# Row maxima moved behind the last transform, late statistics moved into the attention images, and a longer statistics chain cut into six parts

## The chip, the cores and the metric

The kernel runs on one core of one Trainium2 chip. The metric is the device time of one execution in microseconds. The engines named below are TensorE (PE, matmuls), VectorE (DVE), ScalarE (ACT), GpSimd (POOL) and SyncE (SP, which issues the DMAs).

## The reference, cut to what matters

The input is a batch of 32 images, 64 channels, 28 x 28. Four blocks follow each other, each on a group norm of the running x, each added to x: a convolution with mixed expert weights, a quantised convolution, a two-dimensional DCT, and attention with four heads.

```
x = x + _L0_conv_ref(_gn(x), ...)
x = x + _L1_conv_ref(_gn(x), ...)
x = x + _L2_conv_ref(_gn(x))
x = x + _L3_conv_ref(_gn(x), ...)

# _L2_conv_ref
y = jnp.einsum('bchw,vw->bchv', x, Wx)
out = jnp.einsum('bchv,kh->bckv', y, Wy)

# _L3_conv_ref (it normalises its input once more)
xn = ((xg - mean) * jax.lax.rsqrt(var + EPS)).reshape(B, C, H, W)
qkv = (xs @ w_proj.T + b_proj).reshape(B, H * W, N_HEADS, 3 * D_K)
attn = jnp.einsum('bihk,bjhk->bijh', q, k) * D_K ** 0.5
attn = jax.nn.softmax(attn, axis=2)
h = jnp.einsum('bjhk,bijh->bihk', v, attn)
h = h @ w_out.T + b_out
h = h * jax.nn.sigmoid(h)
h = h + xs
```

## The kernel before, in words

Two images lie on the 128 partitions as one pair, 16 pairs (`NP`) in all, and x stays on the chip. The engines run instruction lists written out by hand, and semaphores tie them together; each engine does its list strictly in order.

**The third block (DCT).** Four steps for each pair, `step2(k, q)` for k = 0 to 3, are pipelined over pairs. ScalarE copies between them. Step 3 is the last transform of a pair, and VectorE's `add2(q)` adds its result (banks 6 and 7) to x, then takes the pair's statistics with `stats(q)` (two bn_stats and a bn_aggr). On TensorE, `step2(3, q)` waits until the addition of pair q - 1 is done.

**Row maxima.** The softmax of an image needs the maximum of each row of its scores before its scores are exponentiated. TensorE computes these in 25 units of 128 rows an image (`NM`), each in two chunks (one bank each), and VectorE reduces each chunk (`take_max`). The units run 10 (`AHEAD`) and a full image ahead. The first four units use banks 0 to 3, and the dictionary `EARLY_MAX` says after which pass of the transform's pipeline they stand. Unit 2 waits until VectorE has reduced unit 0, unit 3 until it has reduced unit 1. Later chunks turn through banks 5 to 7, so a chunk waits for the reduction of the chunk three before it. Units 6 and 10 have a q and a k product between their chunks (`LATE_PRODUCTS`). After the last unit of an image VectorE joins the two chunks' maxima (`join_max`), TensorE transposes them and `split_max` writes their negatives, which SyncE stores and loads back beside the queries. The first scores of the image wait for that.

**The fourth block (attention).** `l3(s)` runs for 32 images s, in 28 steps u each. In a step TensorE computes scores, a unit of maxima for a later image (no unit in steps 0, 4 and 22), and in every second step the weighing of the values. ScalarE does the exponentials. Odd images also have a q and a k product at steps 2 and 4, even ones a v product at step 4 and an output product at step 22. `split_max` of the next image stands at step 18, and `reciprocals` of the softmax's sums at step 6, behind a DMA (`spread`) that SyncE issues after all the transfers of the image before.

**Statistics for the attention's input.** The group norm of pairs 6 to 15 in front of the fourth block is worked out by VectorE in small operations on 128 x 10 numbers, and the fourth block's own group norm from that. The parts are `group_front` (the sums to a variance, 7 operations), a square root on ScalarE (`roots`, with a table load before and one after it), `group_back` (5 operations), the scaling (3), a second front, a second root, a second back, and `affine` (6). "3b" names the first norm, "4b" the second. GpSimd's `tokens` uses the result for pair 6 first in image 8, behind the v product and the division for image 7.

Of the kernel before, what the change touches and what calls it, by code (L numbers as in the profile page):

```python
# [66 lines left out]
def build(nc, x_in, params, w0_in, w1_in, out, q_dram, k_dram, neg_dram):  # L67
    ctx = ExitStack()
    with ctx:
# [328 lines left out]

        EARLY_MAX = {16: (0,), 17: (1, 2), 18: (3,)}
        EARLY_CHUNKS = 8  # L400
# [290 lines left out]
        def _(act):  # L691
# [191 lines left out]
            def l3(s):  # L883
                for what in ring(s):
# [13 lines left out]
                    else:  # L898
# [9 lines left out]
                        if what == 18 and s == 2:  # L908
                            roots("3b")
                        if what == 18 and s == 4:  # L910
                            roots("4b")
# [385 lines left out]
        def _(dve):  # L1297
# [257 lines left out]


            def add2(q):

                dve.wait_ge(s_t2[3], q + 1)
                for b, (t0, t1) in enumerate(((0, 4), (4, NT))):  # L1560
                    xc = xp(q).rearrange("p (k v) -> p v k", v=W)[:, 4 * t0:4 * t1, :]
                    v.tensor_tensor(xc, xc, ps[:, 6 + b, 0:(t1 - t0) * TT].rearrange("p (v k) -> p v k", k=H),
                                    ALU.add).then_inc(s_v2, 1)
                dve.wait_ge(s_v2, 2 * (q + 1))
                stats(q)

            def second_front(name, again):

                span = STATS[name]
                n = slice(*span)  # L1570
                v.scalar_tensor_tensor(mv_scaled[:, n, 0], dev[:, n], 0.5, grstd[:, n], ALU.mult, ALU.mult)
                link(v.tensor_tensor(mv_scaled[:, n, 1], grstd[:, n], grstd[:, n], ALU.mult))
                link(v.tensor_tensor(mv_scaled[:, n, 1], mv_scaled[:, n, 1], mv[:, n, 1], ALU.mult))
                group_front(again, mv_scaled, shift3)

# [22 lines left out]
            for p in range(NP + 3):  # L1598
# [4 lines left out]
                if p == 10:  # L1603
                    group_back("3a", grstd)
                    second_front("3a", "4a")
                if p == 11:
# [47 lines left out]
            def l3(s):  # L1654
                for u in range(NU):
# [4 lines left out]
                    if u == U_MT and s + 1 < B:  # L1660
                        split_max(s + 1)
                    if u == 14 and s == 2:
                        group_front("3b", mv, gmean)
                    if u == 14 and s == 4:
                        group_back("3b", grstd)
                        second_front("3b", "4b")
                    if u == 14 and s == 6:
                        group_back("4b", scale3)
                        affine("4b")
                    if u == U_RECIP and s >= 1:  # L1670
# [93 lines left out]
```

## Time and profile before

| | us |
|---|---|
| median of 3 runs | 1494.92 (1491.91 to 1499.92) |
| the profiled execution | 1497.84 |
| its span, first to last instruction | 1496.0 |
| TensorE busy | 1385.8 (93%) |
| VectorE busy | 1142.4 (76%) |
| ScalarE busy | 1053.1 (70%) |
| mean granted TensorE clock | 0.979 of full |

Busy time of an engine is not its need: an engine that waits in the middle of its list holds up all that stands behind. Where the text speaks of a time such as 431.37, it is microseconds from the start of the span. The fourth block's image 0 runs from about 474 to about 505.

### The profile page before, as it was taken

The numbers are of one execution on the slowest core, as the hardware profiler recorded it, in microseconds if no ns is written. First come the engines' busy times: TensorE is split into PE (matmuls) and PEld (weight loads), VectorE is DVE, ScalarE is ACT, GpSimd is POOL, SyncE is SP. The second block draws the span as 40 slices with busy tenths as digits, with TensorE's granted clock in tenths as the row PEclk, the third lists the DMA queues.
The fourth block names the chain that finished last, engine by engine and source line by source line (L and its number), as shares of the span: only waits on it lengthen the run. The fifth ranks groups of instructions, "written<-read, shape, count | busy, mean of one in ns | idle before, by whom it ended". The sixth has DMA issues, their size and how long they took to land.

```text
span 1496.0 us, 53539 instructions
## 1 busy us (share of the span) xinstructions
PE 1385.8 (93%) x23330; PEld 788.7 (53%) x23330; DVE 1142.4 (76%) x2461; ACT 1053.1 (70%) x1468; POOL 408.9 (27%) x300
## 2 busy tenths in 40 slices
PE   2999899999979999898999999999999999999996
PEld 1556466668853545454545455455554545545552
DVE  7778465556878888787879788888887888878863
ACT  3654477766632787777777777777777777877886
POOL 1410111101413215142251523505233151523110
PEclk9999999999987999999999999999999999999998
DMA  9000777750044173534637355372543636346322
GB/s 220 19 2 7 129 125 126 125 89 2 6 104 110 8 119 39 97 60 77 119 21 131 46 91 107 32 132 28 109 79 58 129 14 129 57 80 118 24 21 29
DMA packets 59266, 112.86 MB, mean 75 GB/s; under 512 B 20600, under 2 KB 45432, under 8 KB 58904
## 3 DMA queue, kind: packets, MB, share of 16 engines
q1 hardware_dynamic: 59032, 109.44, 44.3%
q8 instruction: 183, 3.00, 0.8%
q14 instruction: 51, 0.42, 0.1%
HBM read 54.23 MB, written 26.10 MB: 54 GB/s over the span
## 4 chain that ended last, share of the span: by engine, by line
PE 40%; DVE 21%; issue 14%; DMA 12%; SPq 7%; ACT 4%; POOL 2%; ACTq 0%; POOLq 0%; DVEq 0%
PE ps L1111 16%; DVE arena L1595 14%; DMA arena<-arena 7%; PE ps L1190 7%; PE ps L1016 6%; PE ps L989 4%; SPq L461 3%; ACT arena L904 2%; DMA k_dram<-arena 2%; PE ps L1034 2%; PE ps L1084 2%; PE ps L1170 2%; DVE bn L1310 1%; SPq L425 1%; POOL arena L652 1%
## 5 line engine op out<-in xcount | busy, mean ns | idle before, releaser
L1595 DVE TENSOR_REDUCE arena<-ps 128x1 f32<-128x392 f32 x1600 | 810.8, 559 | 156.8 <-PE ps L1111 156.4
L904 ACT ACTIVATE arena<-ps 112x784 f32<-112x784 f32 x896 | 698.2, 825 | 190.8 <-PE ps L1111 188.3
L1111 PE MATMUL ps<-arena 112*32 112x392 bf16 (+2 forms) x13312 | 696.2, 334 | 37.8 <-DVE arena L1595 17.9
L1111 PEld LDWEIGHTS ps<-arena 112*32 112x32 bf16 (+2 forms) x13312 | 358.0, 95 | 431.1 <-issue 117.9
L1190 PE MATMUL ps<-arena 112*32 112x392 f32 x3584 | 378.9, 493 | 0.3 <-ACT arena L904 0.3
L652 POOL TENSOR_TENSOR arena<-arena 128x784 f32<-128x784 f32 x31 | 57.9, 1869 | 561.5 <-DMA arena<-arena 561.5
L1016 PE MATMUL ps<-arena 96*64 96x392 f16 x1536 | 146.8, 334 | 8.8 <-ACT arena L783 8.4
L783 ACT ACTIVATE arena<-ps,arena 128x784 int16<-128x784 f32 x128 | 115.6, 912 | 48.9 <-PE ps L1016 46.3
L1190 PEld LDWEIGHTS ps<-arena 112*32 112x32 f32 x3584 | 114.6, 110 | 39.1 <-ACT arena L904 1.0
L1016 PEld LDWEIGHTS ps<-arena 96*64 96x64 f16 x1536 | 84.0, 110 | 60.6 <-ACT arena L783 21.5
L1517 DVE TENSOR_SCALAR arena<-arena 128x784 f16<-128x784 int16 x128 | 55.7, 435 | 78.2 <-ACT arena L783 76.6
L989 PE MATMUL ps<-arena 64*64 64x392 f32 x1152 | 104.3, 504 | 5.0 <-ACT arena L729 5.0
L591 POOL TENSOR_TENSOR arena<-arena 128x784 f16<-128x784 f32 x16 | 26.0, 1624 | 196.8 <-ACT arena L758 196.8
L989 PEld LDWEIGHTS ps<-arena 64*64 64x64 f32 x1152 | 53.5, 136 | 42.5 <-issue 13.6
L1310 DVE BATCH_NORM_STATS2 bn<-x 128x6 f32<-128x392 f32 x128 | 66.3, 560 | 6.0 <-DMA x<-x_in 4.0
L1084 PE MATMUL ps<-par,arena 112*128 112x112 f32 x448 | 56.8, 280 | 1.7 <-ACT arena L809 1.6
L1084 PEld LDWEIGHTS ps<-par,arena 112*128 112x128 f32 x448 | 53.8, 196 | 4.3 <-issue 2.8
L1034 PE MATMUL ps<-arena 128*64 128x392 f16 x512 | 55.2, 329 | 0.0
L630 POOL TENSOR_TENSOR arena<-arena 128x784 bf16<-128x784 f32 x32 | 54.2, 1693 | 2.6
L626 POOL TENSOR_TENSOR arena<-arena 128x784 f32<-128x784 f32 x32 | 54.0, 1688 | 2.6
L1111 PE MATMUL ps<-arena,par 128*32 128x392 f32 x512 | 52.8, 509 | 1.9
L624 POOL CAST arena<-arena 128x784 bf16<-128x784 f32 x32 | 26.8, 837 | 85.7 <-ACT arena L845 54.9
(130 smaller groups left out, 951.7 us busy)
## 6 DMA issues: line engine op xcount, KB each, us to landing
arena<-arena SPq DMA_DIRECT2D x256, 84.2 KB, 2.8
arena<-q_dram SPq DMA_DIRECT2D x64, 294.0 KB, 4.8
arena<-k_dram SPq DMA_DIRECT2D x64, 294.0 KB, 4.6
q_dram<-arena SPq DMA_DIRECT2D x48, 196.0 KB, 6.7
k_dram<-arena SPq DMA_DIRECT2D x48, 196.0 KB, 4.1
x<-x_in SPq DMA_DIRECT2D x8, 784.0 KB, 21.0
out<-x SPq DMA_DIRECT2D x16, 392.0 KB, 5.2
arena<-arena SPq DMA_DIRECT2D x124, 49.0 KB, 6.0
```

What stands on the lines that cost most here:

```text
L652: nc.gpsimd.tensor_tensor(a, a, den[:, :], ALU.mult).then_inc(s_head, 1)
L783: nc.scalar.activation(halves(whole[u % 4]), two(2 * (u % 2)), ACT.Copy, scale=ratio[:, u % NG:u % NG + 1]).then_inc(s_round, 1)
L904: nc.scalar.activation(probs[w % 2][:, 2 * pair:2 * pair + 2, :], two(2 * place, rows=slice(0, TT)), ACT.Exp).then_inc(s_taken, 1)
L989: last = nc.tensor.matmul(ps[to:to + C, 3 + 2 * (p % 2) + c, 0:CH], tap_w[p % 2][rows, tap, :], rhs, start=(tap == 0), stop=(tap == 8))
L1016: last = nc.tensor.matmul(ps[at:at + C, 2 * (u % 2) + c, 0:CH], w1[:, g, y, at:at + C], rhs, start=(y == 0), stop=(y == 2), tile_position= ...
L1034: last = nc.tensor.matmul(ps[im * C:(im + 1) * C, bank + c, 0:CH], sdiag[:, half, g, :], quant[2 * (p % 2) + im][:, g, c * CH:(c + 1) * CH ...
L1084: last = nc.tensor.matmul(ps[:, bank, n * TT:(n + 1) * TT], src, P("dct", TT), start=True, stop=True)
L1111: last = nc.tensor.matmul(to[at:end, :], stationary[:, at:end], moving, start=start, stop=stop, tile_position=(0, at))
L1190: last = nc.tensor.matmul(ps[32 * h:32 * h + 32, BANK_ACC, 0:CH], vs[s % 4][:, jt, h, :], probs[w % 2][:, h, :], start=(jt == 0), stop=(jt ...
L1310: last = v.bn_stats(bn4[:, p % 4, c, :], halves(xp(p))[:, c, :])
L1517: v.tensor_scalar(quant[2 * (p % 2) + u // NG][:, u % NG, :], whole[u % 4][:, :], QN, QP, ALU.max, ALU.min).then_inc(s_quant, 1)
L1595: v.tensor_reduce(mx[img % 2][:, c, unit:unit + 1], ps[:, max_bank(n), 0:CH], AX.X, ALU.max).then_inc(s_mf, 1)
```

## The change

Units 2 and 3 of the first row maxima both stand behind the last transform on TensorE. The statistics of pairs 13, 14 and 15 leave the transform's loop on VectorE and are taken in image 0, behind steps 18, 21 and 24. The norm chain of pairs 6 to 15 stood in images 2, 4 and 6 (step 14); now it stands in images 2, 3, 4, 5 and 7 (step 14) and image 8 (step 2). ScalarE's second root moves from image 4 to image 5, step 18 in both.

```diff
-        EARLY_MAX = {16: (0,), 17: (1, 2), 18: (3,)}
+        EARLY_MAX = {16: (0,), 17: (1,), 18: (2, 3)}
...
-                        if what == 18 and s == 4:
+                        if what == 18 and s == 5:
                             roots("4b")
...
+            LATE_STATS = 13
+
             def add2(q):
...
-                dve.wait_ge(s_v2, 2 * (q + 1))
-                stats(q)
-
-            def second_front(name, again):
-
-                span = STATS[name]
-                n = slice(*span)
+                if q < LATE_STATS:
+                    dve.wait_ge(s_v2, 2 * (q + 1))
+                    stats(q)
+
+            def scaled(name):
+
+                n = slice(*STATS[name])
                 v.scalar_tensor_tensor(mv_scaled[:, n, 0], dev[:, n], 0.5, grstd[:, n], ALU.mult, ALU.mult)
...
-                group_front(again, mv_scaled, shift3)
...
+                    if s == 0 and u in (18, 21, 24):
+                        p = LATE_STATS + (u - 18) // 3
+                        dve.wait_ge(s_v2, 2 * (p + 1))
+                        stats(p)
                     if u == 14 and s == 2:
                         group_front("3b", mv, gmean)
+                    if u == 14 and s == 3:
+                        group_back("3b", grstd)
                     if u == 14 and s == 4:
-                        group_back("3b", grstd)
-                        second_front("3b", "4b")
-                    if u == 14 and s == 6:
+                        scaled("3b")
+                    if u == 14 and s == 5:
+                        group_front("4b", mv_scaled, shift3)
+                    if u == 14 and s == 7:
                         group_back("4b", scale3)
+                    if u == 2 and s == 8:
                         affine("4b")
```

TensorE's list at the end of the third block, as a difference. L1084 are the DCT matmuls (the last row with x7 is the last transform), L1111 the chunks of the row maxima (8 to a unit) and, with `par`, the products.

```order
 L1081 MATMUL ps<-par,arena 112x128 x7
 L1084 MATMUL ps<-par,arena 128x112 x7
-L1111 MATMUL ps<-arena 32x392 x16
+L1111 MATMUL ps<-arena 32x392 x8
 L1084 MATMUL ps<-par,arena 128x112 x7
-L1111 MATMUL ps<-arena 32x392 x28
+L1111 MATMUL ps<-arena 32x392 x36
 L1111 MATMUL ps<-arena,par 32x392 x4
 L1111 MATMUL ps<-arena 32x392 x4
```

Unit 2 (8 matmuls) has moved from ahead of the last transform to behind it.

VectorE's list in the same place, first before. L1562 are the additions to x of pairs 14 and 15, L1310 and L1312 the statistics, L1595 the reductions of the maxima, L1629 the joining.

```order
-L1562 TENSOR_TENSOR x<-x,ps 128x16x28
-L1562 TENSOR_TENSOR x<-x,ps 128x12x28
-L1310 BN_STATS bn<-x 128x6 x2
-L1312 BN_AGGR mv<-bn 128x2
-L1595 TENSOR_REDUCE arena<-ps 128x1 x4
-L1562 TENSOR_TENSOR x<-x,ps 128x16x28
-L1562 TENSOR_TENSOR x<-x,ps 128x12x28
-L1310 BN_STATS bn<-x 128x6 x2
-L1312 BN_AGGR mv<-bn 128x2
-L1595 TENSOR_REDUCE arena<-ps 128x1 x46
```

And the same of the changed kernel, where the line numbers are those of its own file:

```order
+L1564 TENSOR_TENSOR x<-x,ps 128x16x28
+L1564 TENSOR_TENSOR x<-x,ps 128x12x28
+L1596 TENSOR_REDUCE arena<-ps 128x1 x4
+L1564 TENSOR_TENSOR x<-x,ps 128x16x28
+L1564 TENSOR_TENSOR x<-x,ps 128x12x28
+L1596 TENSOR_REDUCE arena<-ps 128x1 x46
```

The reductions now follow the additions directly. The three statistics are found again in image 0, behind the two operations of `split_max` (L1640, L1641):

```order
+L1640 TENSOR_SCALAR arena<-ps 25x128
+L1641 SCALAR_TENSOR_TENSOR arena<-ps,arena 25x128
+L1310 BN_STATS bn<-x 128x6 x2
+L1312 BN_AGGR mv<-bn 128x2
+L1596 TENSOR_REDUCE arena<-ps 128x1 x6
+L1310 BN_STATS bn<-x 128x6 x2
+L1312 BN_AGGR mv<-bn 128x2
+L1596 TENSOR_REDUCE arena<-ps 128x1 x4
+L1310 BN_STATS bn<-x 128x6 x2
+L1312 BN_AGGR mv<-bn 128x2
+L1596 TENSOR_REDUCE arena<-ps 128x1 x16
```

Before, 26 reductions stood there in one row.

## Rows read from the trace of the kernel before

**Rows 1.** The page: the span, and the busy time of each engine.
```profile
span 1496.0 us, 53539 instructions
...
PE 1385.8 (93%) x23330; PEld 788.7 (53%) x23330; DVE 1142.4 (76%) x2461; ACT 1053.1 (70%) x1468; POOL 408.9 (27%) x300
```

**Rows 2.** Timeline of VectorE, 418 to 470: start, length, engine, line, operation, [idle before].
```profile
429.68 1.66 DVE L1562 TENSOR_TENSOR x<-x,ps 128x448 f32<-128x448 f32 x2 [0.72 <-PE ps L1084]
431.37 1.04 DVE L1310 BATCH_NORM_STATS2 bn<-x 128x6 f32<-128x392 f32 x2
...
432.68 1.98 DVE L1595 TENSOR_REDUCE arena<-ps 128x1 f32<-128x392 f32 x4
437.70 1.65 DVE L1562 TENSOR_TENSOR x<-x,ps 128x448 f32<-128x448 f32 x2 [3.04 <-PE ps L1084]
...
440.69 4.35 DVE L1595 TENSOR_REDUCE arena<-ps 128x1 f32<-128x392 f32 x9
...
451.61 13.33 DVE L1595 TENSOR_REDUCE arena<-ps 128x1 f32<-128x392 f32 x28 [0.22 <-PE ps L1111]
```

**Rows 3.** Timeline of TensorE, 426 to 470.
```profile
427.78 1.79 PE L1084 MATMUL ps<-par,arena 112*128 112x112 f32 x14
...
433.77 0.63 PE L1111 MATMUL ps<-arena 112*32 112x392 bf16 x8 [3.76 <-DVE arena L1595]
...
441.88 2.32 PE L1111 MATMUL ps<-arena 112*32 112x392 bf16 x20 [3.44 <-DVE arena L1595]
```

**Rows 4.** Timeline of VectorE in image 0, 494 to 504.8.
```profile
496.83 3.02 DVE L1595 TENSOR_REDUCE arena<-ps 128x1 f32<-128x392 f32 x6
...
500.94 4.01 DVE L1595 TENSOR_REDUCE arena<-ps 128x1 f32<-128x392 f32 x8 [0.26 <-PE ps L1111]
```

**Rows 5.** Waits of TensorE in image 2: total, times, longest.
```profile
PE ps L1111 <- ACT arena L904: 2.3, 2, 1.7
PE ps L1135 <- DVE arena L1595: 0.7, 1, 0.7
```

**Rows 6.** Waits of TensorE in image 4.
```profile
PE ps L1135 <- DVE arena L1595: 2.3, 1, 2.3
```

**Rows 7.** Waits of TensorE in image 6.
```profile
PE ps L1135 <- DVE arena L1595: 2.0, 1, 2.0
PE ps L1111 <- DVE arena L1595: 1.6, 1, 1.6
```

**Rows 8.** Timeline of VectorE in image 4, 617 to 622.5.
```profile
618.01 0.20 DVE L1334 RECIPROCAL tmp<-root 128x10 f32<-128x10 f32 x1
...
619.11 0.17 DVE L1571 SCALAR_TENSOR_TENSOR mv_scaled<-dev,grstd 128x10 f32<-128x10 f32 x1
...
619.61 0.17 DVE L1321 STREAM_SHUFFLE swapped<-mv_scaled 128x20 f32<-128x20 f32 x1
...
620.67 1.98 DVE L1595 TENSOR_REDUCE arena<-ps 128x1 f32<-128x392 f32 x4
```

**Rows 9.** Timeline of VectorE in image 6, 685 to 692.
```profile
687.42 0.20 DVE L1334 RECIPROCAL tmp<-root 128x10 f32<-128x10 f32 x1
...
689.75 1.98 DVE L1595 TENSOR_REDUCE arena<-ps 128x1 f32<-128x392 f32 x4
```

**Rows 10.** Busy time by stretch, with the granted clock (PEclk), in three stretches.
```profile
434.00:447.70 13.70, 10.26 (x82) 5.16 (x74) 8.65 (x18) 0.43 (x1) 0.00 (x0) 0.50 0.01 1
...
457.90:478.40 20.50, 20.19 (x189) 6.01 (x193) 19.25 (x42) 2.50 (x4) 1.71 (x2) 0.50 0.67 152
...
621.80:625.20 3.40, 3.40 (x37) 1.25 (x32) 2.27 (x6) 1.33 (x2) 2.09 (x2) 0.50 0.07 9
```

**Rows 11.** Timeline of SyncE's queue, 660 to 681 (images 5 and 6).
```profile
661.26 0.26 SPq L474 DMA_DIRECT2D neg_dram<-arena  x1
...
674.70 0.60 SPq L502 DMA_DIRECT2D arena<-arena  x1
```

**Rows 12.** Line L1644 (the reciprocals): VectorE's idle time before it.
```profile
  DMA arena<-arena: 25.5, 11
```

More of the change, by code:

```diff
@@ L1604, in _ @@
                     group_back("3a", grstd)
-                    second_front("3a", "4a")
+                    scaled("3a")
+                    group_front("4a", mv_scaled, shift3)
                 if p == 11:
```

## The prediction

> **What bounds the kernel now.** I read the page first. TensorE is busy for 93% of the span, VectorE for 76%, and the profiled execution's span is 1496.0 us [rows 1]. That share says nothing yet about the three places that the diff touches, so I went to the order of events there.
>
> First place, the end of the last transform. On VectorE [rows 2] the addition of pair 14 starts at 429.68, its statistics at 431.37, and the first row maximum at 432.68: statistics cost 432.68 - 431.37 = 1.31 us each. Then four maxima, and VectorE idles 3.04 us until the addition of pair 15 at 437.70. TensorE [rows 3] shows why. Behind unit 1 it stands 3.76 us, from 430.0 to 433.77, because the next thing in its order is unit 2, which waits for the maxima of unit 0, and these stand behind the statistics of pair 14. Only after unit 2 comes the last transform. Then unit 4 waits until 441.88, for maxima that stand behind the addition and the statistics of pair 15. From 440.69 on VectorE is the pace: 28 maxima in 13.33 us without a gap, 0.476 us each [rows 2].
>
> Second place, the images. In image 0 six maxima take 3.02 us, and eight take 4.01 us after 0.26 us of idle time [rows 4]: 0.50 us a maximum against the 0.476 of the unbroken row. VectorE is so nearly full that it can hardly catch up. What it is given there, TensorE waits for.
>
> Third place, the statistics chains of pairs 6 to 15. The waits of TensorE on the maxima are 0.7 us in image 2, 2.3 us in image 4 and 2.0 us in image 6 [rows 5, 6, 7], each once, at the maximum behind the chain. Image 4 shows the lengths [rows 8]: back part 619.11 - 618.01 = 1.10 us, scaling 619.61 - 619.11 = 0.50, front part 620.67 - 619.61 = 1.06, in all 2.66. Image 6 has a back part and the affine part, 689.75 - 687.42 = 2.33 us [rows 9], so affine is 2.33 - 1.10 = 1.23. Image 2 has a front part alone, 1.06. The wait is the chain less 0.36 (1.06 to 0.7; 2.66 to 2.3; 2.33 to 2.0): the banks hold about 0.36 us of lead.
>
> **The change part by part.**
>
> A, end of the last transform. In the new order the transform stands ahead of unit 2. It then waits for the addition of pair 14, which ends at 431.34 [rows 2]; ScalarE's copy for it is earlier, since TensorE's part before it ended at 429.57. At the full clock 14 such matmuls take 1.79 us [rows 3], so it ends at 433.2. VectorE has no statistics of pair 14 in its way: four maxima from 431.4, 1.98 us, to 433.4. The addition of pair 15 follows at once, 1.65 us, to 435.05. Without statistics of pair 15 the maxima of unit 2 start at 435.1 instead of 440.69. Gain 5.6 us, which is 1.31 + 3.04 + 1.31: two statistics and the idle time. The third statistics, of pair 13, gain nothing here: VectorE stood idle for 0.72 us behind them [rows 2]. Behind this point VectorE paces everything, and the scores' other inputs (products, splits, stores) hang on TensorE's units 6 and 10, which move with it. What could change the 5.6 is the clock. It was granted at half from 434.0 to 447.7 and from 457.9 to 478.4 [rows 10], and the products between the maxima, in the first of these stretches, made VectorE wait. If they find the full clock, up to 1.9 us more is gained; if the second product now finds the half clock as well, as much is lost. I take 5.6, ends 3.7 and 7.5.
>
> B, image 0. Three statistics enter VectorE's queue behind steps 18, 21 and 24. Each delays the next maximum by 1.31 us, and by 0.08 more, for two maxima overlap by that and statistics don't: 1.4. The maxima queue behind them, and TensorE's chunks behind those, since only three banks turn. The first stalls TensorE for 1.4 - 0.36 = 1.0. The second is partly covered by step 22, which has no maxima. From 499.85 (496.83 + 3.02) to 504.95 (500.94 + 4.01) [rows 4] nine maxima need 9 x 0.476 = 4.3 of 5.1 us, so 0.8 is spare: 0.6 remains. The third has no spare left ahead of it, for the lead was spent: 1.4. Sum 3.0, taken as 3.1. Bounds: 3 x (1.4 - 0.36) - 0.8 = 2.3 and 3 x 1.4 = 4.2.
>
> C, the chains. Now at step 14: front in image 2 (0.7, as before), back in image 3 (1.10 - 0.36 = 0.74), scaling in image 4 (0.14), front in image 5 (0.7), back in image 7 (0.74). Affine stands at step 2 of image 8. There step 4 follows, which has no maxima but a product: TensorE comes to its next needed bank more than 1.23 us later, so 0. If that cover were gone, 0.9. Sum 3.0 against 5.0: gain 2.0. The other bound is 0, if each cut costs its whole length again. GpSimd's first use of these affine numbers is in image 8 behind the product of step 4 and behind the division for image 7, so it is not late; in image 6 they were merely early.
>
> D, the clock in image 4. After the 2.3 us wait the clock was at half from 621.8 to 625.2, TensorE busy for all 3.40 us of it [rows 10]. Half of that, 1.7, is the most it cost; VectorE was busy for 2.27 of it, so I take 1.2. With 0.14 in place of 2.3 there I expect no fall. Ends 0 and 1.7.
>
> E, ScalarE's second root. It moves from image 4 to image 5. Its two table loads will make TensorE wait wherever they stand, as those of the first root do in image 2 (2.3 us [rows 5]), so the move itself saves nothing. But in image 6 TensorE waits 1.6 us [rows 7] for maxima behind a reciprocal, which waits for a DMA. That DMA stands at the end of a row of transfers which begins in image 5 with the store at 661.26 and reaches the spread at 674.70 [rows 11]. The store is issued when step 18's transposed maxima are split, and the root stands behind step 18, so the transfers run on while TensorE waits for the root. A wait of about the same size then falls into time that was lost anyway. Gain up to 1.6. VectorE met such a wait 11 times, 25.5 us in all [rows 12], so its size is not fixed. The back part now in image 3 stands before step 18 and shifts the transfers with it, so I count nothing there.
>
> Sum: 5.6 - 3.1 + 2.0 + 1.2 + 1.6 = 7.3 us. The profiled execution took 1497.84 us (1.84 around its span), so 1490.5. It was 2.9 us above the median of 1494.92. D and E hang on waits that differ between executions; in a median one I give them half: 5.6 - 3.1 + 2.0 + 0.6 + 0.8 = 5.9, and 1494.92 - 5.9 = **1489.0 us**.
>
> **A rule weighed.** The clock fell to half where TensorE had stood for 2.29 us and had been disturbed shortly before [rows 6, 10]; in image 2 waits of 0.7 and 2.3 us [rows 5] left it at full. Image 0 will now have three waits of 1.0, 0.6 and 1.4 us within some 9 us. The Trainium skill, "TensorE: Matmul & The Clock Gate", section "Why this matters for your kernels", says that idle gaps between matmul bursts send the clock back to half rate. By that rule the new waits could drop the clock in image 0, and it speaks against the change; the row of image 2 speaks for none. By the row B stays 3.1, by the rule it becomes 3.1 + 1.7.
>
> **Rivals.**
> 1. Main case, all parts as above, within 0.5% of 1494.92: 1487.5 to 1493. Chance 0.45.
> 2. The products find the full clock and the half-clock stretch at the start of image 0 shortens too: another 1.9 and some 1.5 us, 5.9 + 3.4 = 9.3, 1485.6. For it: TensorE's gap of 3.76 us before 434.0 shrinks to about 1.4. Against: a gap of some 2 us ahead of unit 4 remains. Chance 0.30.
> 3. Image 0 takes nearly all: statistics at 4.2, a clock fall of 1.7, D and E nothing. 5.6 - 4.2 - 1.7 + 2.0 = 1.7, so 1493.2. In the trace nothing excludes it. Chance 0.15.
> 4. The maxima gain nothing: the scores of image 0 wait for transfers that don't move. Against it: TensorE ran into image 0 without idle time. B stays: -3.1 + 2.0 + 1.4 = +0.3, no change, 1494.6. Chance 0.04.
> 5. Slower. The clock stays at half from the first maxima through most of image 0, because TensorE, which only follows VectorE there, is now disturbed again from step 18 on. Work of TensorE at half takes twice as long: a half-clock stretch longer by t costs t/2. The gain of 5.9 is gone when it is 12 us longer, and 0.5% slower is reached at 27 us. Through all of image 0 to its end at 505, against 478.4 now, it is 27 us: -5.9 + 13.3 = +7.4, 1502.3. Against it: dense work from 474 on raised the clock within some 4 us. Chance 0.06.
>
> **How the numbers follow.** Executions of before span 1491.91 to 1499.92, and 0.5% (7.5 us) is about what a measurement of this kernel can tell from no change. 1489.0 lies 5.9 below, so a gain of the predicted kind is on the near side of that bound. Faster by over 0.5% (under 1487.4): all of rival 2 and part of the main case's noise, 0.34. Slower by over 0.5% (over 1502.4): rival 5 and noise, 0.07. Within: 0.59. The range reaches from rival 2 with its bounds (1483.5) to rivals 3 and 4 (1496.0).
>
> **What would show it.** The interval from the last transform to the first of the unbroken maxima should shrink by 5 to 6 us, with the transform at about 431.4 and no 3 us idle time on VectorE. Image 0 should be some 3 us longer, with waits of TensorE behind the three statistics. The waits in images 3, 4, 5 and 7 should be about 0.7, 0.1, 0.7 and 0.7, none at step 2 of image 8, no half clock in image 4, and the reciprocal of image 6 should find its data. The prediction is wrong if the maxima start 5 us earlier and the first scores don't, or if the half-clock stretches have other lengths by 10 us.

## The result, and the profile after

The changed kernel takes 1489.86 us (median of 20 executions, 1484.42 to 1496.22) where the kernel before takes 1496.03 (median of 20). The ratio is 0.9956, 95% interval 0.9942 to 0.9969: 6.2 us less, a gain clear of noise and below half a per cent. Beside the last experiments it was measured once more, at 0.9946 (0.9930 to 0.9962). The page of the changed kernel, against [rows 1]:

```profile
span 1488.0 us, 53542 instructions
...
PE 1384.4 (93%) x23330; PEld 793.6 (53%) x23330; DVE 1142.2 (77%) x2461; ACT 1052.5 (71%) x1468; POOL 408.7 (27%) x300
```

The busy times are the same within 1.4 us while the span is 8.0 us shorter: the work is the same, and what went is waiting. VectorE at the end of the last transform (timeline, columns as in [rows 2]; L1564 are the additions, L1596 the maxima):

```profile
427.86 1.68 DVE L1564 TENSOR_TENSOR x<-x,ps 128x448 f32<-128x448 f32 x2 [0.93 <-PE ps L1084]
431.51 1.65 DVE L1564 TENSOR_TENSOR x<-x,ps 128x448 f32<-128x448 f32 x2 [1.97 <-PE ps L1084]
433.08 1.97 DVE L1596 TENSOR_REDUCE arena<-ps 128x1 f32<-128x392 f32 x4
435.13 1.68 DVE L1564 TENSOR_TENSOR x<-x,ps 128x448 f32<-128x448 f32 x2
436.72 4.34 DVE L1596 TENSOR_REDUCE arena<-ps 128x1 f32<-128x392 f32 x9
441.90 0.57 DVE L1596 TENSOR_REDUCE arena<-ps 128x1 f32<-128x392 f32 x1 [0.84 <-PE ps L1111]
```

From the addition of pair 14 at 431.51 to the first maximum of unit 2 at 436.72 it is now 5.2 us; before it was 440.69 - 429.68 = 11.0 [rows 2]. The addition of pair 15 has no idle time ahead of it. The place as a whole lies 1.8 us later than before (431.51 against 429.68). That part of the kernel is unchanged. This execution had 3.4 us at half clock there (398.6 to 402.0), but that is not shown to be the cause: the changed kernel's second profile had none, and its addition of pair 14 stands at 431.26. Over all fourteen profiles the place lies between 427.90 and 432.75. And removing the statistics of pair 13 did indeed gain nothing: VectorE idles 1.97 us in its place.

TensorE in the same stretch, against [rows 3]:

```profile
431.41 0.52 PE L1111 MATMUL ps<-arena 112*32 112x392 bf16 x8
433.31 1.79 PE L1084 MATMUL ps<-par,arena 112*128 112x112 f32 x14 [1.39 <-DVE x L1564]
435.03 0.85 PE L1111 MATMUL ps<-arena 112*32 112x392 bf16 x16
437.90 2.32 PE L1111 MATMUL ps<-arena 112*32 112x392 bf16 x20 [2.02 <-DVE arena L1596]
```

The last transform waits 1.39 us for the addition, where unit 2 waited 3.76 us for the maxima, and it runs at the full clock in 1.79 us. Image 0 on VectorE, with the three statistics, against [rows 4]:

```profile
492.20 0.28 DVE L1641 SCALAR_TENSOR_TENSOR arena<-ps,arena 25x128 bf16<-25x128 f32 x1
492.40 1.01 DVE L1310 BATCH_NORM_STATS2 bn<-x 128x6 f32<-128x392 f32 x2
493.45 0.21 DVE L1312 BATCH_NORM_AGGREGATE mv<-bn 128x2 f32<-128x12 f32 x1
493.69 2.93 DVE L1596 TENSOR_REDUCE arena<-ps 128x1 f32<-128x392 f32 x6
496.54 1.02 DVE L1310 BATCH_NORM_STATS2 bn<-x 128x6 f32<-128x392 f32 x2
...
497.84 1.98 DVE L1596 TENSOR_REDUCE arena<-ps 128x1 f32<-128x392 f32 x4
499.74 1.02 DVE L1310 BATCH_NORM_STATS2 bn<-x 128x6 f32<-128x392 f32 x2
...
501.05 2.93 DVE L1596 TENSOR_REDUCE arena<-ps 128x1 f32<-128x392 f32 x6
```

No idle time stands between them: the six maxima take 2.93 us, the unbroken 0.48 each, so VectorE is behind all the way. Waits of TensorE in image 0 (total, times, longest):

```profile
PE ps L1111 <- DVE arena L1596: 2.3, 3, 1.0
```

To see all images at once I take an image's length as the time from its first exponential on ScalarE (line 904) to the next image's first. In us, from the profiled executions:

| image | 0 | 1 | 2 | 3 | 4 | 5 | 6 | 7 | 8 |
|---|---|---|---|---|---|---|---|---|---|
| before | 30.3 | 30.6 | 34.1 | 30.6 | 38.4 | 30.6 | 35.3 | 30.6 | 32.7 |
| changed | 32.9 | 30.8 | 34.1 | 31.6 | 33.1 | 33.4 | 31.5 | 31.6 | 32.6 |

An undisturbed image has 30.6 us when odd and 31.4 when even (image 0, which has no output product, about 30). From the addition of pair 14 to the first exponential it was 45.3 us and is 39.3. So the span's difference of 8.0 us is: 6.0 gained at the end of the transform, 2.6 lost in image 0, 4.4 gained in images 2 to 8, 1.8 lost ahead of it all, and 2.2 gained behind image 8, where nothing was changed (with a loss of 0.1 in image 1).

### The profile page after: what moved, and what is told of

Same layout as the page of the kernel before. It is cut to its first block, busy times and chain, and to the rows that moved or that the text cites. A ratio compares the mean times of both kernels' runs of the same rounds, so it can differ in the third digit from the quotient of the medians.

```text
span 1488.0 us, 53542 instructions
## 1 busy us (share of the span) xinstructions
PE 1384.4 (93%) x23330; PEld 793.6 (53%) x23330; DVE 1142.2 (77%) x2461; ACT 1052.5 (71%) x1468; POOL 408.7 (27%) x300
## 4 chain that ended last, share of the span: by engine, by line
PE 43%; DVE 21%; issue 14%; DMA 10%; SPq 6%; ACT 4%; POOL 1%; ACTq 0%; POOLq 0%; DVEq 0%
PE ps L1111 16%; DVE arena L1596 15%; PE ps L1190 7%; DMA arena<-arena 7%; PE ps L1016 6%; PE ps L989 5%; SPq L461 3%; PE ps L1084 2%; ACT arena L904 2%; PE ps L1034 2%; PE ps L1170 2%; DMA k_dram<-arena 2%; POOL arena L652 1%; DMA q_dram<-arena 1%; DVE bn L1310 1%
## 5 line engine op out<-in xcount | busy, mean ns | idle before, releaser
L1596 DVE TENSOR_REDUCE arena<-ps 128x1 f32<-128x392 f32 x1600 | 810.1, 558 | 152.4 <-PE ps L1111 151.9
L1111 PE MATMUL ps<-arena 112*32 112x392 bf16 (+2 forms) x13312 | 695.9, 332 | 33.2 <-ACT arena L904 15.6
L1111 PEld LDWEIGHTS ps<-arena 112*32 112x32 bf16 (+2 forms) x13312 | 361.9, 95 | 420.6 <-issue 112.2
L1310 DVE BATCH_NORM_STATS2 bn<-x 128x6 f32<-128x392 f32 x128 | 66.3, 559 | 5.9 <-DMA x<-x_in 3.9
L1084 PE MATMUL ps<-par,arena 112*128 112x112 f32 x448 | 56.4, 279 | 3.2 <-ACT arena L809 1.6
L1084 PEld LDWEIGHTS ps<-par,arena 112*128 112x128 f32 x448 | 53.7, 195 | 5.7 <-issue 4.2
L626 POOL TENSOR_TENSOR arena<-arena 128x784 f32<-128x784 f32 x32 | 54.1, 1690 | 2.6
L1111 PE MATMUL ps<-arena,par 128*32 128x392 f32 x512 | 52.8, 508 | 1.9
```

The costliest lines, as they stand in the source:

```text
L1084: last = nc.tensor.matmul(ps[:, bank, n * TT:(n + 1) * TT], src, P("dct", TT), start=True, stop=True)
L1111: last = nc.tensor.matmul(to[at:end, :], stationary[:, at:end], moving, start=start, stop=stop, tile_position=(0, at))
L1310: last = v.bn_stats(bn4[:, p % 4, c, :], halves(xp(p))[:, c, :])
L1596: v.tensor_reduce(mx[img % 2][:, c, unit:unit + 1], ps[:, max_bank(n), 0:CH], AX.X, ALU.max).then_inc(s_mf, 1)
```

## The experiments

Each ran with five rounds against the kernel before, in three sets of four; the kernels of a set shared one chip.

| kernel | median us | before us | ratio | 95% interval |
|---|---|---|---|---|
| order of units alone | 1490.65 | 1493.48 | 0.9977 | 0.9962 to 0.9991 |
| late statistics alone | 1492.92 | 1493.48 | 0.9999 | 0.9976 to 1.0022 |
| chain alone | 1491.95 | 1493.48 | 0.9982 | 0.9967 to 0.9997 |
| changed, statistics back | 1485.24 | 1493.48 | 0.9947 | 0.9929 to 0.9964 |
| changed, statistics at step 4 | 1482.18 | 1493.10 | 0.9938 | 0.9915 to 0.9961 |
| statistics and chain at step 4 | 1488.70 | 1493.10 | 0.9968 | 0.9954 to 0.9982 |
| changed, statistics twice | 1490.07 | 1493.10 | 0.9975 | 0.9960 to 0.9989 |
| changed, root back | 1486.80 | 1493.10 | 0.9956 | 0.9937 to 0.9975 |
| step 4 of even images | 1479.43 | 1494.40 | 0.9897 | 0.9871 to 0.9924 |
| statistics twice at step 4 | 1482.07 | 1494.40 | 0.9915 | 0.9899 to 0.9931 |
| fronts at step 22 | 1480.80 | 1494.40 | 0.9902 | 0.9884 to 0.9921 |
| changed kernel again | 1486.92 | 1494.40 | 0.9946 | 0.9930 to 0.9962 |

The theory on record was the prediction's: five terms, two at the end of the transform and in image 0, three in the chain. The rivals were that one edit did everything, and that a cost given up in one place only turns up in another.

**The order of units alone.**

```diff
-        EARLY_MAX = {16: (0,), 17: (1, 2), 18: (3,)}
+        EARLY_MAX = {16: (0,), 17: (1,), 18: (2, 3)}
```

> The kernel before with unit 2 moved behind the last transform, nothing else. Theory (two causes at the end of the last transform, each with its own price): the transform no longer waits for the maxima of unit 0, so VectorE's 3.0 us of idle time ahead of the addition of pair 15 goes; the two statistics (1.31 us each) stay. From the start of the addition of pair 14 to the first maximum of unit 2: 11.0 us before, 8.0 here (5.2 in the changed kernel). Time 3.0 us under the kernel before, ratio 0.998. Rival (the statistics alone were what mattered, and with them in place VectorE is busy until then anyway): the interval stays above 10 us, and the time is that of before.

Measured: VectorE's timeline of this kernel, with the statistics in place and the idle time gone:

```profile
430.42 1.64 DVE L1562 TENSOR_TENSOR x<-x,ps 128x448 f32<-128x448 f32 x2 [0.84 <-PE ps L1084]
...
433.42 1.98 DVE L1595 TENSOR_REDUCE arena<-ps 128x1 f32<-128x392 f32 x4
435.32 1.64 DVE L1562 TENSOR_TENSOR x<-x,ps 128x448 f32<-128x448 f32 x2
...
438.31 4.35 DVE L1595 TENSOR_REDUCE arena<-ps 128x1 f32<-128x392 f32 x9
```

The interval is 438.31 - 430.42 = 7.9 us, 3.1 less than before, and the ratio is 0.9977. One line of the dictionary gives about half of what the whole change gives. The rival falls.

**The late statistics alone.**

```diff
+            LATE_STATS = 13
...
-                dve.wait_ge(s_v2, 2 * (q + 1))
-                stats(q)
+                if q < LATE_STATS:
+                    dve.wait_ge(s_v2, 2 * (q + 1))
+                    stats(q)
...
+                    if s == 0 and u in (18, 21, 24):
+                        p = LATE_STATS + (u - 18) // 3
+                        dve.wait_ge(s_v2, 2 * (p + 1))
+                        stats(p)
```

> The kernel before with the statistics of pairs 13 to 15 taken in image 0 (steps 18, 21, 24), nothing else; unit 2 still stands ahead of the last transform. Theory: without the statistics of pair 14 the maxima of unit 0 come 1.3 us earlier, and the transform with them; without those of pair 15 another 1.3 us; the transform also runs at the full clock, since the gap ahead of it is shorter, 1.5 us more: the interval falls from 11.0 to about 6.9 us. Image 0 pays 2.7 us (waits of TensorE of about 1.0, 0.5 and 1.1), so the whole gains 1.3 us, ratio 0.999. Rival (the statistics are hidden in image 0 and the changed kernel's longer image 0 is something else): image 0 keeps its 30.3 us and the whole gains 4 us.

The interval is 6.5 us, 4.5 less than before, and image 0 has 32.7 us, 2.4 more. The 4.5 is more than two statistics (2.6 us), and the last transform shows why. First before, where it stands behind a wait of 3.76 us [rows 3], then here, behind one of 2.25 us:

```profile
434.33 3.33 PE L1084 MATMUL ps<-par,arena 112*128 112x112 f32 x14
```

```profile
434.90 1.81 PE L1084 MATMUL ps<-par,arena 112*128 112x112 f32 x14
```

Before it ran at half clock, here at full, as expected: 1.5 us of VectorE's 3.04 us of idle time were the clock. The ratio is 0.9999 with an interval of half a per cent: no gain can be told. Image 0's cost is where the theory put it. The rival falls, for it wanted 30.3 us in image 0.

**The chain alone**: the six parts and the second root in image 5, `EARLY_MAX` and the statistics as before.

> The kernel before with the chain of pairs 6 to 15 cut into six parts and the second root in image 5, nothing else. Theory: image 4 loses its wait of 2.3 us for the chain and the half clock behind it, image 6 its wait of 2.0 us and its wait for the reciprocal; images 3, 5 and 7 get 0.7 to 1.0 us each. Images 2 to 8 together: 236.8 us in the profile before, 229.4 here less or more 2 for the waits on DMAs; time 3 to 4 us under the kernel before, ratio 0.9975. Rival (a chain costs its length wherever it stands): the six parts cost what three did, images 3, 5 and 7 take back all that 4 and 6 give, ratio 1.000.

Here one number of the expectation is a slip: images 2 to 8 together take 232.4 us in the profile before (the table above adds up to it), not 236.8. Measured are 229.4, so 3.0 us less. The lengths are 34.1, 31.6, 33.8, 33.4, 32.0, 31.6 and 32.9; image 4 had no half clock and image 6 no wait at step 8. Ratio 0.9982. The parts in images 3, 5 and 7 take back 1.0, 2.8 and 1.0 us, images 4 and 6 give 4.6 and 3.3.

**The changed kernel with the statistics back.**

```diff
-            LATE_STATS = 13
+            LATE_STATS = NP
...
-                    if s == 0 and u in (18, 21, 24):
-                        p = LATE_STATS + (u - 18) // 3
-                        dve.wait_ge(s_v2, 2 * (p + 1))
-                        stats(p)
```

> The changed kernel with the statistics of pairs 13 to 15 back behind their additions; order of units and chain as changed. Theory: the end of the transform is 2.6 us longer (interval 7.9 instead of 5.2 us) and image 0 is 2.6 us shorter (30.3 instead of 32.9): the move of the statistics is worth nothing, and this kernel takes what the changed one takes, 1490, within 1 us. Rival (the statistics were worth moving): 2.6 us slower than the changed kernel, 1492.5.

Interval 7.9 us, image 0 30.6 us, ratio 0.9947 where the changed kernel has 0.9956 and 0.9946. So the move of the statistics into image 0 is worth nothing in the whole: 2.7 us gained at the transform, 2.3 to 2.6 lost in image 0.

**Where the statistics cost nothing.** The changed kernel with another place for them:

```diff
-                    if s == 0 and u in (18, 21, 24):
-                        p = LATE_STATS + (u - 18) // 3
+                    if u == 4 and s < 3:
+                        p = LATE_STATS + s
```

> The changed kernel with the three late statistics at step 4 of images 0, 1 and 2 (one each) instead of steps 18, 21 and 24 of image 0. Theory: at step 4 there are no maxima and TensorE works at a product, VectorE stands idle for more than 1.3 us, so the statistics are hidden: image 0 falls from 32.9 to 30.3 us, images 1 and 2 stay at 30.8 and 34.1, the end of the transform keeps its 5.2 us. 2.6 us under the changed kernel, ratio to before 0.994. Rival (what counts is how much VectorE does in an image, not the place): images 0, 1 and 2 are 0.9 us longer each and the total is that of the changed kernel.

Image 0 has 30.4 us, image 1 30.8 and image 2 34.1; the interval keeps its 5.2 us. Not the amount of VectorE's work in an image counts but its place. Ratio 0.9938; its interval overlaps that of the changed kernel, so the gain of 2.5 us stands by the lengths in the profile, not by the times.

**The chain at step 4 too.** The statistics stay at step 4 of images 0 to 2, and the first root stands at step 18 of image 3.

```diff
-                    if u == 14 and s == 2:
+                    if u == 4 and s == 3:
                         group_front("3b", mv, gmean)
-                    if u == 14 and s == 3:
+                    if u == 4 and s == 4:
                         group_back("3b", grstd)
-                    if u == 14 and s == 4:
                         scaled("3b")
-                    if u == 14 and s == 5:
+                    if u == 4 and s == 5:
                         group_front("4b", mv_scaled, shift3)
-                    if u == 14 and s == 7:
+                    if u == 4 and s == 6:
                         group_back("4b", scale3)
-                    if u == 2 and s == 8:
+                    if u == 4 and s == 7:
                         affine("4b")
```

> As the run before, and the chain too at step 4: front in image 3, back and scaling in image 4, second front in image 5, second back in image 6, affine in image 7; first root at step 18 of image 3. Theory: the waits at step 16 (0.94 us in images 2 and 5, 0.98 in 3 and 7, 0.35 in 4) go and nothing takes their place: images 2, 3, 4, 5, 7 at 31.4, 32.4, 31.4, 32.4 and 30.6 us and what the DMAs add. 4.2 us under the run before, ratio to before 0.991. Rival (1.6 us of small operations don't fit at step 4): images 4 and 6 show new waits at step 5 or 7 of 0.5 to 1.5 us.

A miss for both. The ratio is 0.9968 instead of 0.991, and the waits are not in the even images, where the longer pieces stand, but in images 3, 5 and 7, with 34.6, 36.2 and 34.5 us (1.8 of them in images 3 and 5 are the roots). VectorE in image 3 of this kernel:

```profile
567.66 0.18 DVE L1322 TENSOR_TENSOR both<-mv,swapped 128x20 f32<-128x20 f32 x1
567.76 1.66 DVE L1323 TENSOR_TENSOR dev<-mv,swapped 128x10 f32<-128x10 f32 x1
569.45 0.17 DVE L1324 TENSOR_SCALAR gmean<-both 128x10 f32<-128x10 f32 x1
569.53 0.81 DVE L1325 SCALAR_TENSOR_TENSOR tmp<-dev 128x10 f32<-128x10 f32 x1
570.38 0.17 DVE L1326 SCALAR_TENSOR_TENSOR tot<-both,tmp 128x10 f32<-128x10 f32 x1
570.58 1.53 DVE L1327 TENSOR_SCALAR tot<-tot 128x10 f32<-128x10 f32 x1
```

and GpSimd at the same time, splitting the queries of the next pair:

```profile
567.66 1.72 POOL L626 TENSOR_TENSOR arena<-arena 128x784 f32<-128x784 f32 x1
569.45 0.87 POOL L628 CAST arena<-arena 128x784 bf16<-128x784 f32 x1
570.40 1.68 POOL L630 TENSOR_TENSOR arena<-arena 128x784 bf16<-128x784 f32 x1
```

Operations that take 0.17 us elsewhere take 1.66, 0.81 and 1.53 here, and each ends with a GpSimd operation: 569.42 beside 569.38, 570.34 beside 570.32, 572.11 beside 572.08. A front of 1.06 us became 4.6, and TensorE waited 1.9 us for the maxima behind it. In image 5 the second front was held in the same way (1.66, 0.81 and 1.53 us), in image 7 the affine part; there the clock also fell to half for 3.4 us behind the wait (639.8 to 643.3 and 708.1 to 711.5), and without the root these two images grew by 3.8 and 3.9 us, image 3 by 2.2. The trace agrees with what the Trainium skill, "SBUF — State Buffer", section "SBUF: two separate sides", says: VectorE and GpSimd have a pair of ports in common, which one of them holds for a whole instruction while the other is blocked. In even images GpSimd is idle at step 4, and the back part with the scaling took its 1.6 us there without a wait.

**Twice the statistics in image 0.**

```diff
                         dve.wait_ge(s_v2, 2 * (p + 1))
                         stats(p)
+                        stats(p)
```

> The changed kernel with each of the three statistics in image 0 taken twice (the second time to the same place, so the output is the same). Theory: VectorE has nothing to spare behind steps 18, 21 and 24 once one of them stands there, so each further one costs TensorE its whole 1.3 us: image 0 from 32.9 to 36.8 us. Rival (the cost in image 0 comes from something else than the length of the statistics): image 0 grows by less than 2 us.

Image 0 has 38.0 us, 5.1 more than the changed kernel, and image 1 has 32.2, 1.4 more. Two stretches at half clock have appeared (busy time by stretch, columns as in [rows 10]):

```profile
496.60:500.00 3.40, 3.40 (x40) 1.42 (x36) 3.26 (x8) 1.68 (x3) 0.00 (x0) 0.50 0.02 5
506.80:510.20 3.40, 3.40 (x43) 1.53 (x36) 1.38 (x3) 1.79 (x4) 0.00 (x0) 0.50 0.00 0
```

Three further statistics have 4.0 us; the 6.5 are those and the clock. TensorE's waits were twice 2.3 us before it fell. The rival falls.

**The root back in image 4.**

```diff
-                        if what == 18 and s == 5:
+                        if what == 18 and s == 4:
                             roots("4b")
...
-                    if u == 14 and s == 5:
+                    if u == 16 and s == 4:
                         group_front("4b", mv_scaled, shift3)
```

> The changed kernel with the second front at step 16 of image 4 and the second root at step 18 of image 4 as before; the rest as changed. Theory: the wait for the table loads (1.8 us in the image's length) and the front (0.9) go from image 5 to image 4, and image 6 waits for the reciprocal's DMA again, 0.5 to 1.7 us, since nothing delays TensorE in image 5 any more: images 4 to 6 together 98.0 us in the changed kernel, 98.5 to 99.7 here. Rival (image 6 lost its wait by chance): images 4 to 6 together 98.0, the wait at step 8 of image 6 stays away.

Images 4 to 6 take 34.5 + 30.6 + 33.5 = 98.5 us where the changed kernel has 98.0, and the wait is back. VectorE's waits on a DMA in image 6:

```profile
DVE arena L1646 <- DMA arena<-arena: 1.4, 1, 1.4
```

The sum is at the lower end of the forecast for another reason than the forecast's: the second front, put right ahead of the root, lengthened image 4 by 0.3 us at most (it has 34.5, and the undisturbed image with 1.8 for the root, 0.8 for the wait at step 8 and 0.2 for the scaling makes 34.2), while in image 5 it had cost 0.9. TensorE waited 1.0 us for the maxima behind it and then 0.6 for the root, where it was 1.7. So the returned wait nearly cancels against the hidden front, and the times cannot tell this kernel (0.9956) from the changed one (0.9946 and 0.9956).

Over all profiles: with the root in image 4 step 8 of image 6 was late by 1.7, 1.8, 0.5 and 1.4 us (before, the first two experiments, this one); with it in image 5 by nothing in all nine (the changed kernel twice, and seven experiments). Two of these nine had 0.8 and 0.2 us at step 7 instead, and three others 0.5 to 0.7 us at step 19, so image 6 gained somewhat less than the whole wait. In the kernel for even images, below, the root stands in image 7, and step 8 of image 6 is late by 0.7 us again.

How the wait goes can be read on SyncE's queue. The same two transfers as in [rows 11], of the changed kernel:

```profile
656.59 0.26 SPq L474 DMA_DIRECT2D neg_dram<-arena  x1
...
668.71 0.60 SPq L502 DMA_DIRECT2D arena<-arena  x1
```

From the store to the first exponential of image 6 it is 669.60 - 661.26 = 8.3 us before and 666.76 - 656.59 = 10.2 us here: the root makes the image start 1.8 us later. The spread doesn't move with it: it is issued 12.1 us behind the store, where it was 13.4 before. In all fourteen profiles the first distance is 10.2 us where a root stands in image 5 and 8.3 to 8.4 where none does, and the second lies between 12.1 and 13.8.

**The chain at step 4 of even images alone.** Front in image 2, back and scaling in image 4, second front in image 6, second back and affine in image 8; roots in images 3 and 7; statistics at step 4 of images 0 to 2.

```diff
-                    if u == 14 and s == 2:
+                    if u == 4 and s == 2:
                         group_front("3b", mv, gmean)
-                    if u == 14 and s == 3:
+                    if u == 4 and s == 4:
                         group_back("3b", grstd)
-                    if u == 14 and s == 4:
                         scaled("3b")
-                    if u == 14 and s == 5:
+                    if u == 4 and s == 6:
                         group_front("4b", mv_scaled, shift3)
-                    if u == 14 and s == 7:
+                    if u == 4 and s == 8:
                         group_back("4b", scale3)
-                    if u == 2 and s == 8:
                         affine("4b")
```

> The late statistics at step 4 of images 0 to 2, and the chain at step 4 of even images alone, where GpSimd is idle: front in image 2 (behind the statistics, 2.4 us together), back and scaling in image 4 (1.6), second front in image 6 (1.1), second back and affine in image 8 (2.3); roots at step 18 of images 3 and 7. Theory (two conditions make the small operations free: no maxima in that step, and no GpSimd operation on two SBUF inputs beside them): no wait of TensorE on the maxima in images 2 to 8 other than behind a reciprocal; image 2 at 31.4, 3 and 7 at 32.4, 5 at 30.6 us. Operations of 0.16 to 0.24 us each. 4.2 us under the kernel with the statistics alone at step 4, ratio to before 0.991. Rival (step 4 hides 1.6 us at most): images 2 and 8 have a wait of 0.5 us or more at steps 5 to 7.

VectorE in image 2, the statistics and the front in one row:

```profile
530.15 1.03 DVE L1310 BATCH_NORM_STATS2 bn<-x 128x6 f32<-128x392 f32 x2
...
531.78 0.16 DVE L1323 TENSOR_TENSOR dev<-mv,swapped 128x10 f32<-128x10 f32 x1
...
532.46 0.17 DVE L1327 TENSOR_SCALAR tot<-tot 128x10 f32<-128x10 f32 x1
532.54 1.98 DVE L1596 TENSOR_REDUCE arena<-ps 128x1 f32<-128x392 f32 x4
```

No operation is held. Images 2 to 8 have 31.4, 32.5, 31.4, 30.6, 32.8, 32.5 and 31.4 us, 222.6 together where the changed kernel has 227.9; the 1.4 us over in image 6 are waits at steps 8 and 22. The ratio is 0.9897 (0.9871 to 0.9924), against 0.9946 (0.9930 to 0.9962) for the changed kernel on the same chip: this version beats both the kernel before and the changed one. The rival falls: 2.4 us fit.

**Twice the statistics at step 4 of an odd image.** The kernel with the statistics at step 4, with one more line:

```diff
                         stats(p)
+                        if s == 1:
+                            stats(p)
```

> The kernel with the late statistics at step 4 of images 0 to 2, those of pair 14 (image 1, an odd one) taken twice, 2.6 us in all, where the 7 small operations of the front took 4.6 us and held TensorE up by 2.0. Theory (those small operations were held by GpSimd's operations, some by 1.5 us; a bn_stats has one input and is not held): the four bn_stats keep their 0.5 us each beside GpSimd, and image 1 stays under 31.3 us. Rival (step 4 of an odd image has no room for more than 1.3 us, whatever the operations): image 1 grows by 1.3 us or more, and TensorE waits at step 6.

VectorE in image 1, beside the same GpSimd operations (L626 ran from 503.43 to 505.12):

```profile
503.21 1.03 DVE L1310 BATCH_NORM_STATS2 bn<-x 128x6 f32<-128x392 f32 x2
504.27 0.21 DVE L1312 BATCH_NORM_AGGREGATE mv<-bn 128x2 f32<-128x12 f32 x1
504.52 1.04 DVE L1310 BATCH_NORM_STATS2 bn<-x 128x6 f32<-128x392 f32 x2
505.59 0.21 DVE L1312 BATCH_NORM_AGGREGATE mv<-bn 128x2 f32<-128x12 f32 x1
505.83 1.99 DVE L1596 TENSOR_REDUCE arena<-ps 128x1 f32<-128x392 f32 x4
```

Image 1 has 31.4 us, 0.1 over the expected bound; 0.5 of what it has over 30.6 stands at step 20, where image 1 had 0.1 to 0.5 us in other kernels too, and the rest is spread over many steps. None is at step 6. So the place has room for 2.6 us, and the front's trouble was the kind of operation.

**The fronts at step 22.** As the kernel for even images, but the fronts at step 22 of images 2 and 4, the second root in image 5, the second back at step 4 of image 6, affine at step 2 of image 8.

> As the first of this call, but with the two fronts at step 22 of images 2 and 4, the second back at step 4 of image 6 and affine at step 2 of image 8; second root in image 5. GpSimd's division and token step run near step 22 (at 551.4 to 554.3 beside a step 22 at 553.4 to 554.9 in the profile of the kernel with the statistics alone at step 4). Theory: some of the front's operations are held by the division, up to 1.9 us, and where they are, TensorE waits 0.5 to 1 us at step 23; where the division comes later or earlier, nothing. Ratio to before 0.991 to 0.993. Rival (GpSimd has nothing to do with it): the fronts take 1.06 us, no wait.

Ratio 0.9902. The division on GpSimd had ended before each front, so the hold that the theory allowed for was not tried; only GpSimd's token step was still running (until 554.15) when the first addition of image 2 took 0.30 us instead of 0.18. The run can't tell the two apart. Step 22 serves as well as step 4.

**The changed kernel again.**

> The changed kernel itself beside the other three, on the same chip. Theory: ratio to before 0.9956 as on record, some 4.2 + 2.6 us over the first kernel of this call; images 0 to 8 as in its profile on record (32.9, 30.8, 34.1, 31.6, 33.1, 33.4, 31.5, 31.6, 32.6) but for the waits at step 8 of even images, which differ between executions by up to 2 us each. Rival (the lost wait of image 6 was chance): it is back here.

Images 0 to 8: 33.1, 30.8, 34.2, 31.6, 33.1, 33.4, 31.4, 31.6, 33.1. Image 6 has no wait again. Over the best kernel of this set it is 7.5 us.

## Why the prediction was right

Predicted were 1489.0 us, measured 1489.86; forecast was a gain of 5.9, measured 6.2. The closeness is partly luck. The interval of the ratio reaches from 4.6 to 8.7 us of gain, so the time alone doesn't tell 5.9 from the 7.3 of the profile; the kernel before was 1.1 us slower in the measurement than in the three runs that the forecast started from; and the errors of the single steps have both signs. What bears the mechanism is the profile, step by step:

| step | predicted | in the profile |
|---|---|---|
| A, end of the transform | +5.6 | +5.8 to the maxima, +6.0 to the first exponential |
| B, image 0 | -3.1 | -2.7 (1.1 + 0.5 + 1.2) |
| C, chain in parts | +2.0 | +1.5 |
| D, clock in image 4 | +1.2 | +1.2 |
| E, the reciprocal's wait | +1.6 (0.8 in a median execution) | +1.7 |

**A** held in its parts: 3.1 us for the order alone, 2.7 for the two statistics (7.9 to 5.2), nothing for the third. The split depends on what is taken first: with the statistics moved first they give 4.5 (11.0 to 6.5) and the order then 1.3 (6.5 to 5.2), for with either edit alone the last transform already ran at the full clock, behind waits of 1.45 and 2.25 us. That was worth 1.5 us, which the prediction counted as idle time and not as clock. The prediction gave as a sign of being wrong that the half-clock stretches have other lengths by 10 us, and by the letter that came true: the stretch from 434.0 to 447.7 shrank from 13.7 to 3.4 us (439.6 to 443.0). It brought next to no gain beyond the 1.5 us already in A: the rest of TensorE's work there is the first product, at half clock in both profiles, where VectorE waited as before (0.84 and 1.06 us, now 0.84 and 0.90), and chunks, which VectorE paces. In two of the experiments (even images, and twice the statistics at step 4) it stayed at full until behind the products, and the first exponential came 1.6 us earlier (37.7 us after the addition instead of 39.3). The first half of rival 2 does happen, then, in some executions. Its second half, a shorter stretch at the start of image 0, happened in none: that stretch had 20.5 us in all fourteen profiles.

**B** was sized a little high. The second statistics cost 0.5 us and not 0.6, the third 1.2 and not 1.4, and 0.1 of the 3.1 was rounding up; whether step 22 had more to spare or the lead was partly there again is open.

**C** was the mis-sized term. I took TensorE's wait as the cost of a chain, the chain less 0.36. The images grew by more: image 2 by 0.94 us with a wait of 0.7, image 4 by 2.6 with 2.3, image 6 by 2.2 with 2.0. The cover of a chain is therefore some 0.1 to 0.15 us and not 0.36, and a cut in two saves only that. Summed over image lengths the chain cost 0.94 + 2.58 + 2.20 = 5.7 and costs 0.94 + 0.98 + 0.35 + 0.94 + 0.98 = 4.2. Of the 1.5 saved 1.2 are the affine part, which costs nothing at step 2 of image 8. Cutting the rest did next to nothing by itself.

**D** and **E** are what moving and cutting the chain brought besides, and they are larger together than C. In the three profiles with the old chain image 4 had the half clock, and none of the eleven others had it in image 4. So D is no matter of chance, and halving it for a median execution was wrong. In two of the three (order alone, statistics alone) the clock fell behind the chain of image 6 too, a gain that the prediction didn't count. That E is no chance is shown by the root put back. The mechanism, that transfers run on while TensorE waits for the root, was argued from the order in the prediction; the distances on SyncE's queue now bear it out, with the reserve that the spread also came 1.3 us sooner behind the store, for a reason that is open. In time E was not seen, as said above.

**The rule weighed**, taken for idle gaps of any length as the prediction took it, would have put the clock at half in image 0. It didn't fall there in either profile of the changed kernel, nor in the two other kernels with these three statistics, where TensorE's waits were 1.0 us at most; with the statistics doubled, and waits of 2.3 us, it fell twice. The length of a wait doesn't decide it alone: the wait of 2.0 us in image 6 left the clock at full before and was followed by the half clock in two experiments (order alone, statistics alone), and of two waits of 1.9 us, in images 3 and 5 of the kernel with the chain at step 4, only the second was.

What the prediction did not see is that B was avoidable, and that the order of units and a better place for the small operations are worth more than the change as made.

## What to carry to other kernels

When an engine off the critical path is nearly full, small work moved into its busy stretch costs its full length there: first look for the steps in which its regular work pauses, and put the small work behind the last regular piece. Cutting it into parts helps little by itself; hiding it helps wholly. Right ahead of a wait that can't be avoided, such as that for the root, it is hidden too. And before small two-input work goes into such a pause, look at what GpSimd does at that time. A wait in front of a transfer's result costs nothing more if another unavoidable wait is put ahead of it, behind the transfer's start; here this is seen in the image lengths, and was too small to be seen in the time.

## What the runs showed of the hardware that was not expected

- VectorE operations of 128 x 10 numbers lasted 1.66, 0.81 and 1.53 us instead of 0.17 beside GpSimd operations on SBUF, one of them with a single input (L1327, TENSOR_SCALAR, tot<-tot). The bn_stats of 128 x 392 kept its 0.5 us beside the same GpSimd operations.
- While VectorE set the pace with maxima every 0.476 us, TensorE's clock fell to half although its longest wait there was some 0.3 us, and it stayed at half for 20.5 us (457.9 to 478.4 before [rows 10], 453.2 to 473.7 in the changed kernel). It rose again 0.5 to 3.4 us behind the first exponential of image 0.
